# Loads of the first weights, order of the first group's sums and gathers in a recommender's interaction kernel

## The diff under test

Four things are altered. The rotated readings of the first weights come straight from the given tensor for the first 20 features, which do not wrap around, and only the 19 that wrap go through copies in DRAM, which are smaller; VectorE forms the weights' sum before its last table pick instead of behind it, and small tables are loaded by two engines in turn. Both halves of the second weights are loaded before the wait for the gathers, and their low parts are formed in other places among the first products. For the second group 15 instead of 18 gathers stand ahead of GpSimd's first sum, and the three others come at the eighth tile. In the first group the quads' sums are taken in the slot of the low part, two slots sooner. `THIRD` gives the third group the same numbers as before.

```diff
+WRAP = F - ROT + 1
...
+LOW_AT = {0: range(0, 3), 2: (3, 4), 3: (5,), 4: (6,), 5: (7,), 6: (8, 9)}
...
-THIRD_LAST, THIRD_PER_TILE = 8, 2
+EARLY_TILES = TILES - GATHER_FROM
+SECOND, THIRD = (15, 15, 19, 22, 26, 29, 33, 36, 39), (12, 16, 19, 23, 26, 29, 33, 36, 39)
...
-            load_small(sp, range(0, n_small, 3))
-            sp.dma_start(w0_cols[:, 0:F, :], src).then_inc(w0_in, 16)
-            sp.dma_start(w0_cols[:, F:F + ROT - 1, :], src[:, 0:ROT - 1, :]).then_inc(w0_in, 16)
-            for first, n in ((0, F), (F, ROT - 1)):
-                sp.dma_start(w0_rows[F * first:F * (first + n), :].rearrange("(p r) m -> p (r m)", p=F),
-                             w0[0:F * n, :].rearrange("(p r) m -> p (r m)", p=F)).then_inc(w0_in, 16)
-            sp.wait_ge(w0_in, 16 * 4)
...
+            load_small(sp, range(0, n_small, 2))
+            def rotated(flat, first, features, row, step, dst):
...
+            src, n = w0.rearrange("(f g) m -> f g m", g=F), F - WRAP
+            sp.dma_start(w0_cols[:, 0:n, :], src[WRAP:F, WRAP:F, :]).then_inc(w0_in, 16)
+            sp.dma_start(w0_cols[:, n:2 * n, :], src[WRAP:F, 0:n, :]).then_inc(w0_in, 16)
+            sp.dma_start(w0_rows[0:n, :, :], src[WRAP:F, WRAP:F, :]).then_inc(w0_in, 16)
+            sp.dma_start(w0_rows[n:2 * n, :, :], src[0:n, WRAP:F, :]).then_inc(w0_in, 16)
+            rotated(w0, 0, WRAP, F + 1, 1, va)
+            rotated(w0, 0, WRAP, F + 1, F, vb)
+            sp.wait_ge(w0_in, 16 * 4)
+            rotated(w0_cols.rearrange("f g m -> (f g) m"), WRAP, n, 2 * n + 1, 1, va)
+            rotated(w0_rows.rearrange("f g m -> (f g) m"), WRAP, n, n + 1, n, vb)
...
             for k, banks in enumerate(W1_PARTS):
-                if k:
-                    x0_is_gathered(sp, 0)
...
+            x0_is_gathered(sp, 0)
...
-                    if i < (THIRD_LAST if j == 1 else GATHER_LAST) and j + 1 < GROUPS:
+                    if i < (len(SECOND) - 1 if j < 2 else GATHER_LAST) and j + 1 < GROUPS:
...
-            load_small(act, [i for i in range(n_small) if i % 3])
+            load_small(act, range(1, n_small, 2))
...
                 if due(j, s, X1L_AT):
-                    x1_low(due(j, s, X1L_AT)[0])
-                if due(j, s, S0_AT):
+                    n = due(j, s, X1L_AT)[0]
+                    x1_low(n)
+                    if is_whole(n):
+                        sum_x1(n)
+                if due(j, s, S0_AT) and not is_whole(due(j, s, S0_AT)[0]):
                     sum_x1(due(j, s, S0_AT)[0])
...
             for n in range(PICKS):
                 pick_rows(n)
-            dve.wait_ge(v_in, 16 * 2 * RPC)
...
-            w1_low(W1_PARTS[0])
+                if n == PICKS - 2:
+                    first_weights()
+            first_weights_low()
+            w1_low(LOW_AT[0])
...
                 first_product(c)
-                if c == 2:
-                    w1_low(W1_PARTS[1][:2])
-            w1_low(W1_PARTS[1][2:])
+                if c > 0 and c in LOW_AT:
+                    w1_low(LOW_AT[c])
```

More of the change, by code:

```diff
@@ L226, in build @@
         onehot_t = onehot_t[0:SMALL_ROWS]
-        w0_cols = nc.dram_tensor("w0_cols", (F, F + ROT - 1, M), FP32).ap()
-        w0_rows = nc.dram_tensor("w0_rows", ((F + ROT - 1) * F, M), FP32).ap()
+        w0_cols = nc.dram_tensor("w0_cols", (F - WRAP, 2 * (F - WRAP), M), FP32).ap()
+        w0_rows = nc.dram_tensor("w0_rows", (2 * (F - WRAP), F - WRAP, M), FP32).ap()
         x0_rows = nc.dram_tensor("x0_rows", (P, D, FX), FP32).ap()
@@ L407, in _ @@
             sp.dma_start(ident[:], c_ident).then_inc(ident_in, 16)
-            load_small(sp, range(0, n_small, 3))
-            src = w0.rearrange("(f g) m -> f g m", g=F)
-            sp.dma_start(w0_cols[:, 0:F, :], src).then_inc(w0_in, 16)
-            sp.dma_start(w0_cols[:, F:F + ROT - 1, :], src[:, 0:ROT - 1, :]).then_inc(w0_in, 16)
-            for first, n in ((0, F), (F, ROT - 1)):
-                sp.dma_start(w0_rows[F * first:F * (first + n), :].rearrange("(p r) m -> p (r m)", p=F),
-                             w0[0:F * n, :].rearrange("(p r) m -> p (r m)", p=F)).then_inc(w0_in, 16)
-            sp.wait_ge(w0_in, 16 * 4)
-            for flat, row, step, dst in ((w0_cols.rearrange("f g m -> (f g) m"), F + ROT, 1, va), (w0_rows, F + 1, F, vb)):
+            load_small(sp, range(0, n_small, 2))
+            def rotated(flat, first, features, row, step, dst):
                 for r in range(RPC):
@@ L421, in _ @@
                     rows = bass.AP(tensor=flat.tensor, offset=flat.offset + r * step * M,
-                                   ap=[[row * M, F], [RPC * step * M, n], [1, M]])
-                    sp.dma_start(dst[F * r:F * (r + 1), 0:n, :], rows).then_inc(v_in, 16)
+                                   ap=[[row * M, features], [RPC * step * M, n], [1, M]])
+                    sp.dma_start(dst[F * r + first:F * r + first + features, 0:n, :], rows).then_inc(v_in, 16)
+            src, n = w0.rearrange("(f g) m -> f g m", g=F), F - WRAP
[8 more added lines that the diff above has]
+            rotated(w0_rows.rearrange("f g m -> (f g) m"), WRAP, n, n + 1, n, vb)
             sp.dma_start(ids_all[:, 1:GROUPS, :], ids[P:B, :].rearrange("(j p) f -> p j f", p=P)).then_inc(ids_in, 16)
             for k, banks in enumerate(W1_PARTS):
-                if k:
-                    x0_is_gathered(sp, 0)
                 fs = slice(FPB * banks[0], min(F, FPB * (banks[-1] + 1)))
@@ L524, in spread @@
             def spread(g, n):
[L526 to L532, removed]
+                if g == 1 or g == 2:
+                    done = SECOND if g == 1 else THIRD
+                    return done[0] * n // EARLY_TILES if n <= EARLY_TILES else done[n - EARLY_TILES]
                 return min(F, -(-F * n // GATHER_TILES))
@@ L995, in w1_low, with first_weights, first_weights_low @@
                     dve.tensor_tensor(w1_lo[:, cols], w1_stage[:, cols], w1_hi[:, cols].bitcast(FP32), ALU.subtract).then_inc(w1_lo_ready, 1)
+            def first_weights():
+                dve.wait_ge(v_in, 16 * 4 * RPC)
+                for c in range(CHUNKS):
+                    dve.tensor_tensor(vs[0:rows_of(c), c, :], va[0:rows_of(c), c, :], vb[0:rows_of(c), c, :], ALU.add).then_inc(v_prep, 1)
+                dve.wait_ge(v_prep, CHUNKS)
+                dve.tensor_scalar(vs[0:F, 0, :], vs[0:F, 0, :], 0.5, None, ALU.mult).then_inc(v_prep, 1)
+                dve.wait_ge(v_prep, CHUNKS + 1)
+                dve.nop().then_inc(v_prep, 1)
+            def first_weights_low():
+                dve.wait_ge(v_hi_ready, 1)
+                for c in range(CHUNKS):
+                    last = dve.tensor_tensor(v_lo[0:rows_of(c), c, :], vs[0:rows_of(c), c, :],
+                                             v_hi[0:rows_of(c), c, :].bitcast(FP32), ALU.subtract)
+                last.then_inc(v_lo_ready, 1)
             for n in range(PICKS):
                 pick_rows(n)
-            dve.wait_ge(v_in, 16 * 2 * RPC)
[L1001 to L1011, removed]
-            w1_low(W1_PARTS[0])
+                if n == PICKS - 2:
+                    first_weights()
+            first_weights_low()
+            w1_low(LOW_AT[0])
             dve.wait_ge(xp_ready, 1)
```

## What the kernel has to compute

```python
e = jnp.stack([tbl_0[ids[:, 0]], ..., tbl_38[ids[:, 38]]], axis=1)   # (1024, 39, 16)
x0 = xk = e
for W in (f0, f1, f2):            # (39*39, 128), (128*39, 128), (128*39, 128)
    z = jnp.einsum('bfd,bgd->bfgd', x0, xk).reshape(b, f * g, d)
    xk = jnp.einsum('bpd,pm->bmd', z, W)
    outs.append(xk)
z = jnp.sum(jnp.concatenate(outs, axis=1), axis=-1)
h = jnp.concatenate([z, dense_ctx], axis=1)
h = jnp.maximum(h @ W_top1 + b_top1, 0.0)
h = jnp.maximum(h @ W_top2 + b_top2, 0.0)
y = h @ W_top3
```

## Where the time went without the edit

| | before |
|---|---|
| time, median of 3 (lowest to highest) | 1309.08 us (1308.36 to 1309.81) |
| the profiled execution: time, span | 1309.23 us, 1307.4 us |
| TensorE matmul busy | 1261.9 us, 97% |
| VectorE busy | 1154.5 us, 88% |
| GpSimd busy | 966.8 us, 74% |
| ScalarE busy | 783.5 us, 60% |
| share of TensorE in the chain that ended last | 90% |
| start of the first layer-1 matmul | 50.18 us |

### One profiled run, no edit

One profiled execution on the slowest core, in us unless ns is written; L12 is line 12 of the kernel. 1 busy time (PEld: TensorE's weight loads), 2 busy tenths in 40 slices (PEclk: granted clock), 3 DMA queues, 4 the chain that ended last, 5 costly groups with the idle time before them and its releaser, 6 DMA issues.

```text
span 1307.4 us, 22666 instructions
## 1 busy us (share of the span) xinstructions
PE 1261.9 (97%) x5999; PEld 1027.1 (79%) x5999; DVE 1154.5 (88%) x3681; ACT 783.5 (60%) x2415; POOL 966.8 (74%) x965
## 2 busy tenths in 40 slices
PE   3899999999999999999999999999999999999998
PEld 3666777788878888788887888878887888878886
DVE  6899999999899988899889998899989998899970
ACT  1445546675566755667556765667556675666543
POOL 7888678888788787877888787886888765555640
PEclk8899999999999999999999999999999999999999
DMA  6521325213121231203222132211312123120201
GB/s 189 141 60 38 77 71 137 53 26 91 50 61 38 57 81 43 58 25 85 55 58 53 25 89 54 61 45 36 90 41 60 37 61 75 39 57 22 35 1 17
DMA packets 105218, 78.28 MB, mean 60 GB/s; under 512 B 52358, under 2 KB 77904, under 8 KB 104980
## 3 DMA queue, kind: packets, MB, share of 16 engines
q1 hardware_dynamic: 94122, 73.52, 22.1%
q0 software_dynamic: 9408, 2.43, 2.1%
q10 hardware_dynamic: 1560, 0.90, 0.2%
HBM read 16.24 MB, written 4.94 MB: 16 GB/s over the span
## 4 chain that ended last, share of the span: by engine, by line
PE 90%; DVE 3%; POOL 2%; DMA 2%; issue 1%; ACT 1%; SPq 1%; POOLq 0%; DVEq 0%
PE u_ps L664 62%; PE x_ps L639 10%; PE post_ps L693 5%; PE post_ps L684 5%; PE post_ps L703 2%; PE x_ps L632 2%; DVE parts L1043 2%; PE post_ps L711 1%; PE post_ps L582 1%; POOL parts L394 1%; DMA w_rows<-L_rec_f 1%; POOL xg L516 1%; DMA p<-L_rec_f 1%; PE u_ps L684 1%; DVE x_rot L917 1%
## 5 line engine op out<-in xcount | busy, mean ns | idle before, releaser
L1043 DVE SCALAR_TENSOR_TENSOR parts<-u_ps,xp,parts 128x128 f32<-128x128 f32 x2864 | 793.6, 342 | 80.9 <-PE u_ps L664 73.7
L878 ACT ACTIVATE parts<-u_ps,xp 128x128 f32<-128x128 f32 x1872 | 537.9, 372 | 416.0 <-PE u_ps L664 403.7
L394 POOL TENSOR_TENSOR parts<-parts 128x1024 f32<-128x1024 f32 (+1 forms) x508 | 607.5, 1196 | 205.7 <-ACT parts L878 112.2
L664 PE MATMUL u_ps<-w_hi,x_hi 128*128 128x512 f32 (+1 forms) x1280 | 565.8, 442 | 2.2 <-DVE x_lo L927 1.1
L664 PE MATMUL u_ps<-w_hi,x_lo 128*128 128x512 f32 (+1 forms) x1280 | 497.0, 388 | 0.0
L664 PE MATMUL u_ps<-w_lo,x_hi 128*128 128x512 f32 (+1 forms) x1280 | 495.5, 387 | 0.0
L516 POOL DMA_INDIRECT xg<-tbl,ids_all x294 | 283.2, 963 | 84.1 <-issue 61.0
L664 PEld LDWEIGHTS u_ps<-w_hi,x_hi 128*128 128x128 f32 x1280 | 242.0, 189 | 59.5 <-DVE parts L1043 12.5
L664 PEld LDWEIGHTS u_ps<-w_hi,x_lo 128*128 128x128 f32 x1280 | 240.5, 188 | 49.5
L664 PEld LDWEIGHTS u_ps<-w_lo,x_hi 128*128 128x128 f32 x1280 | 242.6, 190 | 46.4 <-issue 6.7
L803 ACT ACTIVATE z_hi<-z_ps 117x512 fp32r<-117x512 f32 (+1 forms) x189 | 114.1, 604 | 40.8 <-DVE z_ps L917 39.3
(11 more groups left out here) (108 smaller groups left out, 669.7 us busy)
## 6 DMA issues: line engine op xcount, KB each, us to landing
x_rot<-xt SPq DMA_DIRECT2D x620, 78.0 KB
x2r<-x SPq DMA_DIRECT2D x256, 32.0 KB
xg<-tbl,ids_all POOLq DMA_INDIRECT x294
x_rows<-xp SPq DMA_DIRECT2D x8, 320.0 KB, 4.0
blk<-x_rows SPq DMA_DIRECT2D x128, 20.0 KB
wt_sb<-W_top SPq DMA_DIRECT2D x1, 768.0 KB
w_cols<-L_rec_f SPq DMA_DIRECT2D x1, 760.5 KB
w_rows<-L_rec_f SPq DMA_DIRECT2D x1, 760.5 KB
```

The lines of the kernel that those rows point to most:

```text
L394: eng.tensor_tensor(s[:, to:to + count], s[:, to:to + count], s[:, of:of + count], ALU.add).then_inc(add_step, 1)
L664: last = pe.matmul(out, x1[:, q % 2, r * P:(r + 1) * P], w[:, cols], start=(k == 0), stop=(k == 2))
L878: act.activation(parts[:, i % 2, features_of(True, j, u) + k, :], u_ps[s % RING][:, k * M:(k + 1) * M], ACT.Copy, scale=xp[:, j % 2, i, f: ...
L1043: dve.scalar_tensor_tensor(acc, prod, x0, acc, ALU.mult, ALU.add).then_inc(dve_part, 1)
```

## Measured

Change in run time: +2.5%.

| | after | before, same runs |
|---|---|---|
| time, median (lowest to highest) | 1341.18 us (1339.63 to 1342.64) | 1309.07 us (1307.96 to 1309.81) |
| ratio, 95% interval | 1.0246 (1.0233 to 1.026) | |
| the profiled execution's span | 1339.3 us | 1307.4 us |
| start of the first layer-1 matmul | 87.74 us | 50.18 us |
| from there to the end of the span | 1251.6 us | 1257.2 us |

The kernel became 2.5% slower. The last two rows split the 31.9 us between the spans: the opening takes 37.6 us longer, everything behind it 5.6 us less. So there are two opposite results, and the first hides the second.

What follows compares the result with a forecast made beforehand. The opening pass and the first of eight groups were taken to end the run directly: 1309.1 us less 0.6 (opening), 5 (quads' sums) and 1.5 (gathers) gives 1302.0 us, range 1297.5 to 1306.5.

Steps and rivals of the forecast that it cites:

- copying less first weight lets these weights load sooner: Opening: second weights, on their way from 31.72 us, load sooner, so ScalarE's copy into xp waits for the gathers instead.
- The opening, put down as 0.6 us shorter: Pass ahead of the first matmul with the second weights: 0.6 us taken of a possible 1.3 us.
- The forecast's way to be slower: Gathers land 3 us later and first-group waits return as waits for banks: about 1311 us; slower was given 0.04.
- The gathers beside the weights: Opening: VectorE's sums and the second weights' second half may hold the gathers back a little; 0.6 of 1.3 us taken.
- 5 us for the quads' sums: First group: summing right behind the low part removes TensorE's waits; 5 us taken of 6.5 us.
- 1.5 us for the gathers: First group: three gathers fewer bring GpSimd's sums forward three times 1.25 us; VectorE had waited 2.2 us; 1.5 us taken.
- priced at 1.5 us in its sum: First group: two banks of products come 0.6 us later, so 5 us of the 6.5 us are taken.
- The rest: Groups behind the first of eight: they keep their order, so whatever the opening and first group gain arrives at the end.

## Looking back

### Why the prediction was wrong

The forecast was 1302.0 us, 7 us less than before; measured were 1341.18 us, 32 us more.

**The main cause.** The copies of wrapping weights and the readings from them have 19 rows each, and each ran at the pace of about one of 16 DMA engines: while only such readings moved, the engines' mean busy share was 0.07 (one of 16 is 0.0625), and 22 GB/s were moved. The copies landed some 35 us after the first was issued (0.74 MB, 21 GB/s), the readings took another 20 us (44.1 to 64.1 us), and the gathered rows and the second weights stood behind them. Moving the boundary to 15 features alone, so that no transfer has 19 rows, brought the kernel from 1341.18 to 1305.09 us; cutting each 19-row transfer into 16 and 3 rows, with the bytes kept, brought it to 1306.42 us. So some 35 to 36 us of the loss hang on the row count, not on bytes, on the number of transfers or on reading the given tensor directly.

**The step that failed: "copying less first weight lets these weights load sooner".** It counted bytes. The four copies had been 2.3 MB in all (two of 760.5 KB, two of 370.5 KB) and became 0.74 MB (four of 180.5 KB), yet took over twice as long (35.0 against 15.0 us). The second weights were issued at 60.93 us, not before 23.14 us as the step needs. The opening, put down as 0.6 us shorter, was 37.6 us longer. The forecast's way to be slower took a slip of 3 us for the gathers' landing and reached 1311 us; that weights could come tens of us late was in no term of it. Nor did the step come true once the boundary stood at 15: the second weights then went out at 23.33 us, no sooner than before the change. The copies took 11.0 us, 4.0 us less than before, but they began 4.3 us later, since the change had put nine table loads (7.5 us of issue) instead of six (3.2 us) ahead of them in the same queue. The forecast had no term for these either.

**The gathers beside the weights: seen, but undersized.** The forecast allowed 0.7 us for gathers held back by the second half of the weights and by VectorE's sums. With the boundary at 15 GpSimd waited 4.51 us for the last rows, against 1.39 us before the change, and the first layer-1 matmul came 2.4 us late, at 52.55 us. Putting the wait for the gathers back ahead of that second half cut GpSimd's wait to 1.44 us and moved the first layer-1 matmul to 49.70 us, with VectorE's work unaltered. So it was the weights, not VectorE. The time became 1302.55 us, 6.1 us less than the kernel before beside it, where the boundary at 15 alone had given 4.7 us; the intervals of these two gains overlap, so the size of this step is less sure than its cause. In this form the opening is 0.48 us shorter than before the change. That does not confirm the 0.6 us of the forecast: an opening that was not altered differed by 1.5 us between two traces (50.18 and 51.71 us).

**The first group: right in total, wrong in its shares.** Forecast were 5 us for the quads' sums and 1.5 us for the gathers, 6.5 us together. By the starts of the matmuls in the traces, the first group, from its first layer-1 matmul to that of the second group, took 145.52 us before and 139.05 us in the changed kernel, so 6.5 us were gained. But the sums moved alone brought it only to 142.27 us, half of that, and made the whole kernel 2.4 us faster (1307.33 against 1309.76 us). TensorE's waits for the sums, 4.9 us, and the wait of 1.6 us at the fourth quad were gone there too; but its waits for VectorE to free a bank rose from 0.8 to 4.0 us. So about half of what was removed returned as waits for banks, which the forecast had named in its way to be slower and priced at 1.5 us in its sum (6.5 us less 5). With the gathers moved as well these waits were 2.7 us, and GpSimd's gathers, 13.0% of the chain that ended last in the 80 us behind the first layer-1 matmul before the change and with the sums alone, were gone from that chain. The other 3.2 us of the first group appear only then. The two terms were counted as separate though one limits the other, and one was too large by about as much as the other was too small, so the right total is in part luck. The gathers alone were not run, so their share is a difference between traces.

**The rest held, but for the second group.** It took 0.6 us longer than before (152.8 against 152.2 us), with the sums alone as well (152.9 us); why stays open. Behind it the two kernels agree within 0.2 us, so what was left of the gain, 5.6 us, arrived at the end. In four further kernels with the same first group and four different openings the stretch from the first layer-1 matmul to the end took 1251.3 to 1253.0 us, in the changed kernel 1251.6 us.

### What to carry to other kernels

Before cutting a transfer to fewer bytes, look at its outermost count: 19 rows ran at the pace of a single DMA engine here (22 GB/s), and 16 and 3 rows, or a boundary a little elsewhere that made it 15 and 24, avoided it. A slow transfer also held up the queue that issues everything behind it (27.8 us to issue six readings, against 2.4 us), so its price is the whole chain of loads, not its own time. Look as well at what else the change puts ahead of that chain in the same queue. When two waits lie in one group, price them together: taking one away can bring another back, as the waits for banks here, and a large loss elsewhere can hide that the group did gain.

### What the runs showed of the hardware

- Readings of 19 rows, in pieces of 512 bytes, moved about 22 GB/s at a DMA share of 0.07. Before the change a stretch with copies of 39 rows moved 378 GB/s at a share of 1.10 and one with readings of 39 rows 193 GB/s at 0.75, with other loads beside them.
- Issuing a transfer took longer while long transfers ahead of it were under way: the same six readings of 20 rows took 4.9 us each (median) behind 19-row copies and 0.36 us each (median) where those copies were cut.
- While nothing ran on TensorE from 44 to 60 us, its granted clock stood at 0.50, the 1.2 GHz level. The first pass after this idle time took 14.95 us against 14.80 us before the change, where the clock was at 0.50 from 28 to 40 us as well: the longer idle time cost next to nothing more.
- A gather's rows landed 4.51 us behind the end of its last instruction while the second half of the second weights, 1.2 MB, loaded beside them, and 1.44 us behind it when that half was held back.
